# A graph layer's node stage: the mean subtracted on VectorE, relu on the way out of PSUM, and six instead of eight edge groups gathered ahead

**Profiler page.** The page is one execution under the profiler, slowest core; times in us unless marked ns, Lnnn a source line. Parts: engine busy times, 40 slices in busy tenths (PEclk is TensorE's granted clock), DMA queues, the critical chain, the costliest instruction groups (busy, mean ns, idle before and its releaser), DMA issues.

```text
span 2070.5 us, 42321 instructions
## 1 busy us (share of the span) xinstructions
PE 1953.6 (94%) x11660; PEld 1517.4 (73%) x11660; DVE 1694.6 (82%) x4727; ACT 383.1 (19%) x725; POOL 1553.6 (75%) x1641
## 2 busy tenths in 40 slices
PE   6999999999999999999999999999999999999998
PEld 6877878777777777777777777777777777777776
DVE  6799898888888888888888888878888878878877
ACT  6522112111111111111111111111111111111111
POOL 6777777777777777777777777777777777777775
PEclk9999999999999999999999999999999999999999
DMA  7333323333333333333333333333333333333332
GB/s 202 84 71 71 73 70 74 73 75 74 73 72 75 74 73 74 74 73 73 75 73 72 76 73 73 73 76 73 73 75 73 72 75 74 72 74 75 72 74 59
DMA packets 161787, 158.45 MB, mean 77 GB/s; under 512 B 88722, under 2 KB 133686, under 8 KB 161754
## 3 DMA queue, kind: packets, MB, share of 16 engines
q0 software_dynamic: 77376, 132.17, 26.4%
q1 hardware_dynamic: 82088, 24.49, 5.4%
q10 hardware_dynamic: 2290, 1.44, 0.2%
HBM read 149.94 MB, written 8.03 MB: 76 GB/s over the span
## 4 chain that ended last, share of the span: by engine, by line
POOL 30%; issue 23%; PE 17%; DMA 16%; DVE 13%; POOLq 1%; ACTq 0%; ACT 0%; DVEq 0%; SPq 0%
POOL y L435 30%; DMA y<-table,idx 16%; PE ps_w L1014 5%; DVE msg L763 4%; DVE hot L782 4%; PE ps_h L1007 3%; DVE dot L757 3%; PE ps_s L1059 3%; PE ps_s L1061 3%; PE ps_w L969 1%; DVE dots L752 0%; PE ps_w L970 0%; POOLq L446 0%; PE ps_h L947 0%; ACT hid L504 0%
## 5 line engine op out<-in xcount | busy, mean ns | idle before, releaser
L435 POOL DMA_INDIRECT y<-table,idx x1580 | 1508.9, 955 | 484.0 <-issue 438.2
L1014 PEld LDWEIGHTS ps_w<-w_fc,hr 100*128 100x128 f32 x3224 | 515.2, 190 | 315.0 <-issue 315.0
L1014 PE MATMUL ps_w<-w_fc,hr 100*128 100x192 f32 x3224 | 634.2, 340 | 0.0
L556 ACT ACTIVATE hr<-ps_h 100x512 f32<-100x512 f32 x403 | 240.7, 597 | 1599.7 <-PE ps_h L1007 1599.7
L1059 PE MATMUL ps_s<-hot,msg 128*128 128x128 f32 x3216 | 453.9, 285 | 74.6 <-DVE msg L773 72.9
L1059 PEld LDWEIGHTS ps_s<-hot,msg 128*128 128x128 f32 x3216 | 402.3, 193 | 129.9 <-DVE msg L773 129.6
L1007 PE MATMUL ps_h<-rad,w_fc 10*100 10x512 f32 x806 | 443.6, 630 | 0.3 <-issue 0.3
L752 DVE TENSOR_TENSOR dots<-y,attr_sb 128x384 f32<-128x384 f32 x396 | 220.3, 556 | 262.7 <-DMA y<-table,idx 262.7
L1061 PE MATMUL ps_s<-hot,msg 128*128 128x128 f32 x3216 | 431.5, 278 | 0.0
L1061 PEld LDWEIGHTS ps_s<-hot,msg 128*128 128x128 f32 x3216 | 398.1, 195 | 0.0
L845 DVE TENSOR_TENSOR acc<-acc,ps_s 64x32 f32 (+1 forms) x1612 | 326.2, 202 | 48.8 <-PE ps_s L1061 3.8
(11 more groups left out here) (99 smaller groups left out, 606.6 us busy)
## 6 DMA issues: line engine op xcount, KB each, us to landing
y<-table,idx POOLq DMA_INDIRECT x1580, 2.8
rad<-in_radial SPq DMA_DIRECT2D x202, 40.0 KB
xres<-in_x SPq DMA_DIRECT2D x7, 560.0 KB, 6.0
out<-xres SPq DMA_DIRECT2D x49, 80.0 KB
table<-y SPq DMA_DIRECT2D x6, 560.0 KB
idx<-in_src SPq DMA_DIRECT2D x202, 4.0 KB
attr_sb<-in_attr SPq DMA_DIRECT2D x202, 16.0 KB
dst_i<-in_dst ACTq DMA_DIRECT2D x1, 808.0 KB, 7.3
```

Of the source, the lines that this page charges most:

```text
L435: nc.gpsimd.indirect_dma_start(out=y[:, j, t, :], out_offset=None, in_=table, in_offset=bass.IndirectOffsetOnAxis(ap=idx[:, j // HALF, col ...
L556: nc.scalar.activation(hr[:, s, :], ps_h[0:N_RADIAL, s, 0:GE], ACT.Relu, scale=K_RADIAL).then_inc(relu_done, 1)
L1014: ins = nc.tensor.matmul(ps_w[:, s, t, 0:NW], hr[:, s, t * P:(t + 1) * P], w_fc2[:, :], start=True, stop=True)
```

**Timings so far.**

| what | value |
|---|---|
| median of three runs | 2079.38 us (2073.46 to 2081.75) |
| profiled execution, its own time | 2072.26 us |
| span of the profiled execution | 2070.5 us |
| TensorE | 1953.6 us (94%) |
| VectorE | 1694.6 us (82%) |
| GpSimd | 1553.6 us (75%) |
| ScalarE | 383.1 us (19%) |
| chain that ended last, by engine | GpSimd 30%, issue 23%, TensorE 17%, DMA 16%, VectorE 13% |

**Task.**

```python
h = relu(layernorm(x))                 # per node; (v - mean) / sqrt(var + 1e-5)
l0 = h[:, :64] @ W_l1_0 * a / 8        # a = node_vec1
l1 = einsum('nud,uw->nwd', h1, W_l1_1) * a / sqrt(32)
y0, y1 = l0[src], l1[src]              # a gathered row for each edge
w = relu(edge_attr_10 @ W_fc1 / sqrt(10)) * sqrt(2) @ W_fc2 / 10
m0 = w0 * y0 * e0                      # e0, e1 = edge_attr_4[:, :1], [:, 1:4]
m1 = (w1 * y0)[:, :, None] * e1[:, None, :]
m2 = (w2 * e0)[:, :, None] * y1
m3 = w3 * einsum('eud,ed->eu', y1, e1) / sqrt(3)
s0..s3 = segment_sum(m0..m3, dst) / 4  # 16 neighbours
out = x + self_linear(h) * a + 0.5 * last_linear(s0..s3) * a / sqrt(96)
```

**Modification.**

- VectorE subtracts the mean from a unit of two blocks in one operation; the transposes read that. ScalarE no longer normalises: it applies relu as it moves the transposes out of PSUM.
- 1 / std is multiplied into the node's scalar, in a small operation on VectorE, and so enters with the operation that already took the products out of PSUM.
- Six groups, nine apart, are gathered ahead in place of eight, in three extra chunks in place of four (24 tiles in place of 32). Their indices come in one transfer, the first of ScalarE's queue, and the first four gathers stand ahead of GpSimd's wait for the destinations.
- Clearing the near part of the accumulator and scaling the last weights go from GpSimd to ScalarE, during the extra chunks. Five weight loads go from ScalarE's queue to SyncE's.
- Distances are taken from the middle of the window, so that one reduction of absolute values replaces a largest and a smallest.

```diff
...
 import concourse.bass as bass
 from concourse import mybir
 from contextlib import ExitStack
+import functools
 
 
 P = 128
...
 NU = len(UNITS)
 AHEAD_UNITS = [(0, 2), (2, 4), (4, 6), (6, 8)]
 AHEAD_CHUNK = 8
-AHEAD_CHUNKS = 4
+AHEAD_CHUNKS = 3
 AHEAD = AHEAD_CHUNKS * AHEAD_CHUNK
 NODE_CHUNKS = CHUNKS + AHEAD_CHUNKS
 NODE_UNITS = NODE_CHUNKS * NU
...
 PAIRS = TURNS // 2
 assert TURNS == 2 * PAIRS + 1
 LAG = 3
-AHEAD_GROUPS = (7, 14, 21, 28, 35, 42, 48, 54)
+AHEAD_GROUPS = (7, 16, 25, 34, 43, 52)
 AHEAD_TURNS = 14
 EARLY = 8
 assert AHEAD == len(AHEAD_GROUPS) * T and max(AHEAD_GROUPS) < AHEAD_TURNS * G and max(AHEAD_GROUPS) < (EARLY - 1) * 2 * G
...
 LATER = NA - AHEAD_NODES
 PIECES = 29
 NEAR = LATER - PIECES * P
+NEAR_PIECES = -(-NEAR // P)
+MIDDLE = (W - 1) / 2
 assert NEAR >= 4 * P and AHEAD_CHUNKS <= 4
 M = 2 * P
 TRASH = NP
...
 AX = mybir.AxisListType
 
 
-def gnn_layer(nc, x, x_a, src, dst, radial, attr, avec, w_lin, w_lin_z, w_self, w_self_z, w_last, wf1, wf2, out):
+def gnn_layer(nc, x, x_a, src, src_ahead, dst, radial, attr, avec, w_lin, w_lin_z, w_self, w_self_z, w_last, wf1, wf2, out):
     ctx = ExitStack()
     with ctx:
         def sb(name, shape, dt=F32):
...
         std = sb("std", [P, AHEAD_CHUNK])
         early = sb("early", [P, 1])
         rstd = sb("rstd", [P, ROWS])
-        shift = sb("shift", [P, ROWS])
+        shift = sb("shift", [P, BLOCKS])
+        scale_a = sb("scale_a", [P, ROWS])
         hid = sb("hid", [P, CHUNK, C])
         hid_t = sb("hid_t", [P, 2, 2, 2 * P])
         idx = sb("idx", [P, 2, HALF * T], I32)
...
         flag_sum = sem("flag_sum")
         flag_set = sem("flag_set")
         order_step = sem("order_step")
+        centred = sem("centred")
+        scale_done = sem("scale_done")
         w_scaled = sem("w_scaled")
         w_end_scaled = sem("w_end_scaled")
         bn_done = sem("bn_done")
...
 
             for c in range(CHUNKS):
                 load_x(c)
+                if c == 1:
+                    sp.dma_start(wself[:, :], w_self).then_inc(ld_w, 16)
+                    sp.dma_start(wselfz[:, :], w_self_z).then_inc(ld_w, 16)
+                    sp.dma_start(w_out[:, :, :], w_last).then_inc(ld_w, 16)
+                    sp.dma_start(w_fc1[:, :], wf1).then_inc(ld_w, 16)
+                    sp.dma_start(w_fc2[:, :], wf2).then_inc(ld_w, 16)
 
             def load_half(i, c, first):
                 k = i * 2 + c
...
 
                 for loaded in (*ld_rad, *ld_idx, *ld_attr):
                     sp.wait_ge(loaded, 16)
-                sp.wait_ge(zeroed, 1)
+                sp.wait_ge(zeroed, NEAR_PIECES)
                 with sp.Fori(0, ND // P) as b:
                     sp.dma_start(sums_d[bass.ds(b * P, P), :], acc[:, 0, 0:4 * P]).then_inc(g_zeroed, 16)
                 with sp.Fori(0, GROUPS) as g:
...
             pool.wait_ge(consts, 4)
             nc.gpsimd.affine_select(out=ident[:, :], in_=ident[:, :], compare_op=ALU.not_equal, fill=1.0, base=0,
                                     pattern=[[-1, P]], channel_multiplier=1).then_inc(consts, 1)
-            nc.gpsimd.tensor_copy(iota_w[:, :], iota_i[:, :]).then_inc(consts, 1)
+            nc.gpsimd.tensor_scalar(iota_w[:, :], iota_i[:, :], MIDDLE, None, ALU.subtract).then_inc(consts, 1)
             nc.gpsimd.affine_select(out=lower[:, :], in_=ones[:, :], compare_op=ALU.is_gt, fill=0.0, base=0,
                                     pattern=[[-1, P]], channel_multiplier=1).then_inc(consts, 1)
             nc.gpsimd.iota(trash_i[:, :], pattern=[[1, 1]], base=TRASH, channel_multiplier=1).then_inc(consts, 1)
-            nc.gpsimd.memset(bounds[:, 0:1], float(W) - 0.5).then_inc(consts, 1)
-            nc.gpsimd.memset(bounds[:, 1:2], float(NEAR - W) + 0.5).then_inc(consts, 1)
+            nc.gpsimd.memset(bounds[:, 0:1], MIDDLE + 0.25).then_inc(consts, 1)
+            nc.gpsimd.memset(bounds[:, 1:2], float(NEAR - W) + MIDDLE + 0.5).then_inc(consts, 1)
             nc.gpsimd.memset(bounds[:, 2:4], -0.5).then_inc(consts, 1)
             nc.gpsimd.memset(span[:, :], 0.0).then_inc(consts, 1)
             pool.wait_ge(consts, 12)
...
             nc.gpsimd.iota(least[:, ramp:GROUPS], pattern=[[0, GROUPS - ramp]], base=P * (IN_LOOP + 1),
                            channel_multiplier=0).then_inc(order_step, 1)
             pool.wait_ge(order_step, 2)
+            def gather_ahead(first, last):
+                for n in range(first, last):
+                    nc.gpsimd.indirect_dma_start(
+                        out=ahead_of(CHUNKS + n // AHEAD_CHUNK)[:, n % AHEAD_CHUNK, :], out_offset=None, in_=x_a,
+                        in_offset=bass.IndirectOffsetOnAxis(ap=ahead_idx[:, n:n + 1], axis=0),
+                    ).then_inc(ahead_rows[n // AHEAD_CHUNK], 16)
+
+            pool.wait_ge(ld_ahead, 16)
+            gather_ahead(0, T)
             pool.wait_ge(ld_dst, 16)
-            nc.gpsimd.tensor_copy(base_f[:, :], dst_i[0:1, 0:TILES:T]).then_inc(dst_step, 1)
+            nc.gpsimd.tensor_scalar(base_f[:, :], dst_i[0:1, 0:TILES:T], MIDDLE, None, ALU.add).then_inc(dst_step, 1)
             nc.gpsimd.tensor_copy(dst_rel[:, :], dst_i[:, :]).then_inc(dst_step, 1)
             nc.gpsimd.tensor_tensor(above[:, :], dst_i[0:1, 0:TILES:T], least[:, :], ALU.subtract).then_inc(order_step, 1)
-            pool.wait_ge(ld_w, 80)
-            for n, (part, scale) in enumerate(((wself[:, 0:MUL0], MUL0 ** -0.5), (wself[:, MUL0:P], MUL1 ** -0.5),
-                                               (wselfz[:, :], MUL1 ** -0.5), (w_out[:, 0:3, :], K_SUM),
-                                               (w_out[0:3 * MUL1, 3, :], K_SUM), (w_out[3 * MUL1:P, 3, :], K_SUM * K_DOT))):
-                nc.gpsimd.tensor_scalar(part, part, float(scale), None, ALU.mult).then_inc(w_end_scaled, 1)
-                pool.wait_ge(w_end_scaled, n + 1)
-            pool.wait_ge(ld_ahead, 16 * len(AHEAD_GROUPS))
-            for n in range(AHEAD):
-                nc.gpsimd.indirect_dma_start(
-                    out=ahead_of(CHUNKS + n // AHEAD_CHUNK)[:, n % AHEAD_CHUNK, :], out_offset=None, in_=x_a,
-                    in_offset=bass.IndirectOffsetOnAxis(ap=ahead_idx[:, n:n + 1], axis=0),
-                ).then_inc(ahead_rows[n // AHEAD_CHUNK], 16)
-            nc.gpsimd.memset(acc[:, :, 0:NEAR], 0.0).then_inc(zeroed, 1)
+            gather_ahead(T, AHEAD)
+
             def table_stored():
                 pool.wait_ge(table_out, 16 * (CHUNKS - 1))
                 pool.wait_ge(table_end, 16 * NU)
...
 
         @block.scalar
         def _(act):
+            act.dma_start(ahead_idx[:, :], src_ahead).then_inc(ld_ahead, 16)
             act.dma_start(wl[:, :], w_lin).then_inc(ld_wnode, 16)
             act.dma_start(wlz[:, :], w_lin_z).then_inc(ld_wnode, 16)
             act.dma_start(a_sb[:, :], avec).then_inc(ld_a, 16)
             act.dma_start(dst_i[:, :], dst).then_inc(ld_dst, 16)
-            for n, g in enumerate(AHEAD_GROUPS):
-                act.dma_start(ahead_idx[:, n * T:(n + 1) * T], src[:, g * T:(g + 1) * T]).then_inc(ld_ahead, 16)
-            act.dma_start(wself[:, :], w_self).then_inc(ld_w, 16)
-            act.dma_start(wselfz[:, :], w_self_z).then_inc(ld_w, 16)
-            act.dma_start(w_out[:, :, :], w_last).then_inc(ld_w, 16)
-            act.dma_start(w_fc1[:, :], wf1).then_inc(ld_w, 16)
-            act.dma_start(w_fc2[:, :], wf2).then_inc(ld_w, 16)
-            act.wait_ge(consts, 3)
 
             def deviation(c, n, first=False):
                 act.wait_ge(aggr_done, c + 1)
...
                 nc.scalar.activation(hid[:, n, :], xres[:, at, :].rearrange("p b c -> p (b c)"), ACT.Relu,
                                      bias=shift[:, at], scale=rstd[:, at]).then_inc(hid_done, 1)
 
-            def normalize_ahead(c, b):
-
-                at = first_of(c) + b
-                row = ahead_of(c)[:, b, 0:C]
-                nc.scalar.activation(row, row, ACT.Relu,
-                                     bias=shift[:, at:at + 1], scale=rstd[:, at:at + 1]).then_inc(hid_done, 1)
-
-            def chunk(c, units, following):
-
-                def move(u):
+            def clear_near(piece):
+                lo, hi = piece * P, min((piece + 1) * P, NEAR)
+                nc.scalar.activation(acc[:, :, lo:hi], ones[:, 0:1].unsqueeze(2).to_broadcast([P, 4, hi - lo]), ACT.Copy,
+                                     scale=0.0).then_inc(zeroed, 1)
+
+            def scale_last(n):
+                part, scale = ((wself[:, 0:MUL0], MUL0 ** -0.5), (wself[:, MUL0:P], MUL1 ** -0.5),
+                               (wselfz[:, :], MUL1 ** -0.5), (w_out[:, 0:3, :], K_SUM),
+                               (w_out[0:3 * MUL1, 3, :], K_SUM), (w_out[3 * MUL1:P, 3, :], K_SUM * K_DOT))[n]
+                nc.scalar.activation(part, part, ACT.Copy, scale=float(scale)).then_inc(w_end_scaled, 1)
+
+            def chunk(c, units, following, beside=()):
+                for u in range(NU):
                     lo, hi = units[u]
```

(99 more changed lines are left out.)

**Estimate beforehand.** GpSimd, issuing table gathers 1.25 us apart, was taken as the bound. Eight more gathers (+10.0 us), an earlier start (-5.5 us) and 1 to 2 us fewer buffer waits gave +3 us: 2082 us, range 2074 to 2091.

**After the run.** The edit cost 0.86% of the run time.

| | before | after |
|---|---|---|
| median of six runs | 2078.11 us (2073.25 to 2081.75) | 2094.22 us (2092.15 to 2102.12) |
| span of the profiled execution | 2070.5 us | 2093.4 us |

The kernel after takes 1.0086 times as long (95% interval 1.0063 to 1.0108): 16 us slower. The forecast was 2082 us, within 0.5%, with 2091 us as its upper bound.

The account below looks back on a forecast made before the run.

Parts of the forecast that it names:

- one pace of 1.25 us: GpSimd's table stream: time is the first table gather's moment, plus 1.25 us for every gather, plus an unchanged tail.
- Eight more gathers, +10 us: Table stream: two groups fewer gathered ahead put eight more gathers into it, 8 x 1.25 = +10.0 us.
- The start, forecast 59 us: First table gather: GpSimd is free by about 40 us, the finished table decides, and the stream begins 5.5 us sooner.
- The seven chunks of the node stage: VectorE in the node stage: seven chunks of 5.4 us, 4.5 us of distances and reductions, done at 54 to 57 us.
- The edge loop doesn't hold the stream: Start of the edge loop: its node chunks end some 4 us earlier, so it doesn't delay the earlier gathers.
- The buffer waits, forecast 1 to 2 us less: Table stream: the wider spacing of the groups gathered ahead saves 1 to 2 us of buffer waits.
- The way to slower that was named: Node stage: subtractions wait on transposes, 1.5 us more per chunk, table ready near 69 us, about 2093 us; slower 0.12.

**Why the prediction was wrong.**

**The main cause.** The kernel got 16 us slower because, with the program that the change gives GpSimd, every gather takes some 8 ns longer. That program issues four row gathers ahead of its wait for the destinations, adds a constant as it converts destinations and window numbers where plain copies were, and has neither the scaling of the last weights nor the memset. With this program put back as it was (and with it the two reductions and no clearing and scaling on ScalarE, which belong to it), and all the rest of the change kept, the kernel took 2074.99 us against 2073.77 us for the kernel before: a ratio of 1.0009, where the whole change had 1.0086. The changed node stage alone, with six groups gathered ahead as in the change, had 1.0020; everything but the node stage had 1.0081. In every kernel with the new program for GpSimd the median gather took 953 to 957 ns (six profiles); in every kernel with the old one, 946 to 949 ns (five profiles). It isn't the chip: on two chips a kernel of each kind was profiled, with the same difference. The kernels with six groups gathered ahead had these paces, from one gather's start to the next, behind gather 200: 1.2504, 1.2516 and 1.2527 us with the old program, 1.2589, 1.2589, 1.2590, 1.2598 and 1.2617 us with the new. That is 8 ns apart in the means, 11 us over 1387 gathers, and all of it is in the gather's duration, as the gap between two is 0.30 us in both. Between the two halves of the change the profiled spans are 14.4 us apart (the medians 12.0 us), and the pace behind gather 200 makes 13.0 us of that.

**What the forecast took as fixed.** It multiplied all gathers, old and new, by one pace of 1.25 us read from the kernel before. That was the step that failed: the missed term is the gather's own duration. Between the kernels before and after as they stand, whose groups differ too, it made 9.6 us behind gather 200 in one pair of profiles and 6.5 us in the other; among kernels with six groups, 11 us. In a kernel that issues 1588 equal instructions on its bounding engine, a change of 0.6% in the pace is 11 us, and the diff left the line of the gather itself untouched, so nothing in the profile before announced it. In the profiled pair, 22.9 us apart where the forecast had 3, the first 200 gathers are the second largest miss (+7.2 us, where 1 to 2 us less had been forecast) and the stream's start the third (2.1 us).

**Eight more gathers, +10 us: right as a term.** 1588 instead of 1580 at 1.2548 us is 10.0 us. In the time the smaller number of groups was nearly paid back when GpSimd's program was the old one: with only the number and spacing of the groups changed the ratio was 1.0021, with the new node stage as well 1.0020, and with all but GpSimd's program changed 1.0009, which is 1 to 4 us. The spacing of nine went with shorter buffer waits there, as was foreseen: the waits of the first 200 gathers, beyond the usual gap of 0.30 us, add up to 0.3, 2.2 and 3.6 us in the three profiles with six groups and the old program, and to 2.5 and 4.8 us in the two of the kernel before. The rest of what was paid back is in the pace and, in the three profiles, in a tail behind the last gather of 12.3 to 12.5 us instead of 14.2 and 15.9 us; why the tail is shorter isn't shown.

**The start, forecast 59 us, measured 61.2 us.** The table was to be complete hardly earlier than before; it was complete later, its last unit being taken at 58.3 us instead of 56.8 us. The seven chunks of the node stage had been sized at 5.4 us each on VectorE from a start near 12 us. They began at 14.1 us, behind a wait of 2.0 us for input rows, and took 44.5 us, of which some 4.3 us were distances and reductions, so 5.7 us each. Three of them came to 5.5 us without these; the first lasted 6.8 us, with 1.1 us of waits for TensorE. The gain in the start was 3.4 us in place of 5.5 us.

**"The edge loop doesn't hold the stream": wrong.** The forecast had the extra chunks end 4 us earlier; they ended 1.8 us earlier (the last unit was taken at 76.2 us instead of 77.9 us), and the first edge group didn't end earlier at all. Both kernels begin the edge loop with TensorE at half clock, the kernel before from about 82 to 88 us and the kernel after from about 78 to 88 us. In the kernel after it thus covered the products of the first edge group: its first four matmuls took 2.56 us instead of 1.96 us and the eight behind them 2.93 us instead of 1.60 us, 1.9 us more together, as much as the extra chunks had gained. The columns are busy time and count of each engine, granted clock, DMA share and GB/s, first of the kernel before and then of the one after:

```profile
75.00:80.00 5.00, 4.67 (x31) 3.34 (x29) 1.92 (x5) 2.01 (x4) 3.78 (x5) 1.00 0.29 69
80.00:85.00 5.00, 5.00 (x15) 3.10 (x15) 4.58 (x10) 1.19 (x2) 3.78 (x5) 0.65 0.31 72
```

```profile
75.00:80.00 5.00, 4.51 (x17) 2.48 (x17) 2.85 (x6) 1.35 (x3) 3.78 (x5) 0.78 0.29 69
80.00:85.00 5.00, 5.00 (x13) 3.01 (x12) 2.99 (x7) 0.60 (x1) 2.00 (x3) 0.50 0.17 44
```

The first edge group's last message of each kernel, again before and then after:

```profile
82.80 0.28 DVE L773 TENSOR_TENSOR msg<-ps_w,dot 128x128 f32<-128x128 f32 x1
```

```profile
83.08 0.28 DVE L786 TENSOR_TENSOR msg<-ps_w,dot 128x128 f32<-128x128 f32 x1
```

The seventeenth gather (number 16) needs the buffer that this message frees. A stream that starts 3.4 us sooner thus waits 2.7 us there, where the one before waited for nothing, and another 3.5 us at 103 us, in place of 2.5 us. In the kernel after the granted clock was 0.50 from 80 to 85 us and 1.00 from 90 to 100 us, and it fell behind a stretch, from 60 to 75 us, in which TensorE's matmuls were 3.9 to 5.0 us busy of every 5. The Trainium skill ("TensorE: Matmul & The Clock Gate", Part 1: The HAM clock gate) says that the engine's clock is gated to 1.2 GHz when idle and rises to 2.4 GHz once it is busy; the trace agrees in these two levels. What brought the fall on, and sooner in the kernel after, isn't shown.

**The buffer waits, forecast 1 to 2 us less, came out longer.** In the profiled pair those of the first 200 gathers rose from 2.5 to 5.5 us, and in the five profiles with six groups and GpSimd's new program they are 5.5 to 9.6 us. In these five gather 200 started at 326.8 to 332.1 us; in the three with six groups and the old program, though the stream began at 62.6 to 65.0 us instead of 58.7 to 64.5 us, at 324.3 to 327.0 us. An earlier start bought no earlier gather 200; 1.6 us of the difference are 200 gathers at 8 ns each.

**The way to slower that was named: near in time by luck, wrong in cause.** 2093 us had been given for a node stage whose units fall out of step, with the table ready near 69 us. The time came to 2094.22 us, but the table was ready at 61 us.

**What stays open.** Which part of GpSimd's program lengthens the gather. The row gathers ahead narrow it down. In these rows of the kernel after (count, shortest/median/longest in ns, first and last start in us), the first three stand ahead of GpSimd's work on the destinations and the nine behind it:

```profile
L420 POOL DMA_INDIRECT acc<-in_x_a,ahead_idx x3: 947/949/950, 5.9 to 8.4; - x3
L420 POOL DMA_INDIRECT acc<-in_x_a,ahead_idx x9: 952/957/957, 18.7 to 28.7; - x9
```

In all six profiles with the new program the second to fourth row gather have a median of 946 to 949 ns, even where they stand at 11.2 to 13.7 us, and those from 19 to 29 us one of 953 to 957 ns. With the old program the row gathers of that stretch are at 946 to 949 ns. So the gather gets slower behind the fourth row gather, and long before ScalarE's clearing (from 59 us) and VectorE's single reduction (at 29.9 us) begin: neither these nor the missing memset, which would stand behind the row gathers, can be what does it. What is left in GpSimd's program is, above all, the addition on the destinations (1.62 us instead of 0.87 us for the copy), the missing weight scaling, which stands ahead of all row gathers in the old program, and the place of the four gathers ahead of the destinations. The constant on the window numbers is applied ahead of the first row gather, so it alone doesn't do it. None of these was tried by itself, and no mechanism is shown. The Trainium skill ("GPSIMD Engine Reference", section 4, When to use GPSIMD) says that for a DMA issued through GpSimd a pair of its cores generates the descriptors in software; the trace agrees in so far as the time is spent as GpSimd's busy time, and why it should take some 8 ns more isn't shown by any run here.

**What to carry to other kernels.**

Where one engine issues the same instruction some 1600 times and bounds the kernel, compare the minimum and median duration of that instruction between two profiles before explaining anything else; 8 ns are 11 us there, and GpSimd's busy share doesn't show them. Work taken off the bounding engine at a time when it waits for another anyway (here 9.3 us for the table) is worth nothing, so ask what ends the wait first. And starting a stream earlier helps only as far as its buffers come free: here 3.4 us were gained at its start, and its first 200 gathers waited 3.1 us longer for buffers. The consumer's start has to move too.

**What the hardware showed beyond that.**

- The duration of GpSimd's indirect DMA instruction differed with what else stood in its program, the gather's own line being the same: shortest 940 to 942 ns with one program and 947 to 950 ns with the other, over 1580 or 1588 gathers of 128 rows of 640 bytes each.
- It depended neither on an added HBM input (953 ns without it, 953 to 957 ns with it) nor on a shift of the index and row buffers in SBUF by 132 bytes (953 ns at the old place, 953 to 957 ns at the new).
- For a gather of 128 rows the traces show a median of 946 to 957 ns of GpSimd, at a pace of 1.25 to 1.26 us, while the time from issue to landing is 2.5 to 2.8 us and overlaps: in this stream the part that bounds is the issuing engine's. The Trainium skill ("DMA: Bandwidth & Descriptors", Anatomy of one DMA, SWDGE path) counts descriptor generation as a small, variable part of one DMA's cost; how much of GpSimd's 946 to 957 ns is descriptor generation no run here shows.
- TensorE's granted clock in the node stage differed between executions of one kernel: in the two profiles of the kernel after it was 0.91 and 1.00 from 20 to 40 us. With six groups and the old node stage it was 0.91 from 20 to 60 us, and the first table gather, which waited for the table, started at 65.0 us, later than in the kernel before (62.7 and 64.5 us, where GpSimd's own work set the start); that the clock did this isn't shown.
